# Attention steps whose 20 transposes go through VectorE's 32x32 blocks and DRAM

### Which function is being tuned?

```python
x = x + attn(layernorm(x))     # attn:
    h = rmsnorm(x, attn_norm_w)
    q, k, v, g = h @ q_w, h @ k_w, h @ v_w, h @ g_w
    q, k = rope(q) * DK ** -0.5, rope(k)
    o = chunk_retention(q, k, v)            # per head: masked, decayed q k^T v, and q S
    o = rmsnorm(o, gnorm_w) * silu(g)
    r = o @ o_w + x
    y = r + (silu(rmsnorm(r) @ gate) * (rmsnorm(r) @ up)) @ down_w
x = x + ffn(layernorm(x))      # silu(x @ w_gate) * (x @ w_up), 2 of 4 kept by size, @ w_down
```

### What was edited?

The transposes by TensorE stay only where a step has no time for another way: `h` of the first step and the output of the last. Elsewhere VectorE writes the source in blocks, turns its 32x32 blocks in place, one DMA stores the result to DRAM and four loads, one for each quarter of the partitions, put the blocks where they belong. SyncE's queue does this for q and k, ScalarE's for the output and `h`; there the engine itself waits for the store before it issues the loads. `h` is now made by VectorE straight from x. GpSimd makes the rows of k for the update (`keep_k`) and one more scalar. TensorE's order becomes Q, K, V, both halves of G, the output projection of the step before (even heads, then odd), the scores, q by the state, the update of the state, the masked scores by v.

```diff
+    qk_dram, on_dram = (nc.dram_tensor(n, (STEPS, 4, 32, 4, 2 * P), F32, kind="Internal").ap() for n in ("qk_dram", "on_dram"))
+    h_dram = nc.dram_tensor("h_dram", (STEPS, 4, 32, 4, P), F32, kind="Internal").ap()
...
+        def load_turned(eng, dst, src, landed):
+
+            for q in range(4):
+                eng.dma_start(dst[32 * q:32 * q + 32].rearrange("j (a n) -> j a n", a=4),
+                              src[:, :, q].rearrange("a j n -> j a n")).then_inc(landed, 16)
...
+            def turn_qk(t):
+                sp.wait_ge(qk_turn, 2 * t + 2)
+                sp.dma_start(qk_dram[t].rearrange("a j q n -> (a j) (q n)"), rs_flat).then_inc(qk_out, 16)
+                sp.wait_ge(qk_out, 16 * t + 16)
+                need(sp, qT_ok, t)
+                need(sp, kT_ok, t)
+                load_turned(sp, qkT, qk_dram[t], qkT_in)
...
             for t in range(STEPS - 3):
                 job = second_job(t + 1)
                 if job is not None:
                     store_job(job, 0)
                     load_raw_down(job)
+                turn_qk(t + 1)
                 store_x2(t)
-                load_x(t + 3)
...
                 if job is not None:
                     store_job(job, 1)
+                load_x(t + 3)
...
+            def keep_k(t):
...
+                pool.tensor_tensor(k_rows, rc[:, H:2 * H], decay.broadcast_to([P, H, DK]), ALU.mult).then_inc(k_ok, 1)
...
+            def turn_h(t):
+                act.wait_ge(h_turn, t)
+                act.dma_start(h_dram[t].rearrange("a j q n -> (a j) (q n)"), h_turned).then_inc(h_out, 16)
+
+            def land_h(t):
+                act.wait_ge(h_out, 16 * t)
+                act.wait_ge(hT_lo, t)
+                load_turned(act, hT_in_place, h_dram[t], hT_in)
+
+            def turn_on(t):
+                act.wait_ge(on_turn, 2 * t + 2)
+                act.dma_start(on_dram[t].rearrange("a j q n -> (a j) (q n)"), sc_flat).then_inc(on_out, 16)
+                act.wait_ge(on_out, 16 * t + 16)
+                need(act, onT_lo, 2 * t)
+                load_turned(act, onT, on_dram[t], onT_in)
...
             def step(t, first, last):
                 if not first:
-                    for j in range(2):
-                        act.wait_ge(onT_ps, 2 * t + j - 1)
-                        act.copy(onTh[:, 4 * j:4 * j + 4].rearrange("p h t -> p (h t)"), ps[:, 4 + j]).then_inc(onT_hi, 1)
+                    turn_on(t - 1)
...
+                else:
+                    on_round(t - 1)
...
-                if not last:
-                    make_h(t + 1)
...
                 if not last:
+                    turn_h(t + 1)
+                act.wait_ge(qkT_in, 64 * t + 64)
+                act.copy(qT.rearrange("p r (a i) -> p r a i", i=32), by_head(qkT)[:, 0:PAIRS]).then_inc(qT_ok, 1)
+                if not last:
+                    land_h(t + 1)
                     hT_round(t + 1)
...
+            def make_h(t):
+
+                dve.wait_ge(scale_ok, t + 1)
+                need(dve, h_turn, t - 1)
+                dve.tensor_scalar(h_rows.rearrange("p (q k j) -> p k q j", q=4, j=32),
+                                  xt[:].rearrange("p (k q j) -> p k q j", q=4, j=32), mv[:, 0:1], nrm[:, 6:7],
+                                  ALU.subtract, ALU.mult).then_inc(h_ok, 1)
+                dve.wait_ge(h_ok, t + 1)
+                need(dve, h_out, 16 * (t - 1))
+                dve.transpose(h_turned, h_rows).then_inc(h_turn, 1)
...
+                if not first:
+                    dve.wait_ge(on_turn, 2 * t)
                 dve.tensor_tensor(rc[:], qkp, cos.broadcast_to([P, 2 * H, DK]), ALU.mult).then_inc(rope_prod, 1)
...
-                if not first:
-                    onT_rest(2 * t)
                 dve.wait_ge(rope_prod, 3 * t + 3)
...
+                for a in range(2):
+                    dve.tensor_tensor(qk_blocks[:, :, 2 * a:2 * a + 2],
...
+                                      .broadcast_to([P, H, 2, 32]), ALU.mult).then_inc(qk_ok, 1)
+                if not last:
+                    aggregate()
+                for a in range(2):
+                    dve.wait_ge(qk_ok, 2 * t + 1 + a)
+                    dve.transpose(rs_flat[:, 512 * a:512 * a + 512], qk_flat[:, 512 * a:512 * a + 512]).then_inc(qk_turn, 1)
                 if first:
                     split_pieces(dve, 8, 12, False)
+                else:
+                    onT_rest(2 * t)
                 if not last:
-                    aggregate()
+                    make_h(t + 1)
+                dve.wait_ge(qkT_in, 64 * t + 64)
+                dve.tensor_copy(kT.rearrange("p r (a i) -> p r a i", i=32), by_head(qkT)[:, PAIRS:2 * PAIRS]).then_inc(kT_ok, 1)
...
+                    dve.tensor_tensor(on_blocks, sc[:].rearrange("p h (q i) -> p h q i", i=32),
+                                      heads.broadcast_to([P, H, 4, 32]), ALU.mult).then_inc(on_ok, 1)
+                    dve.wait_ge(on_ok, t + 1)
+                    for a in range(2):
+                        dve.transpose(sc_flat[:, 512 * a:512 * a + 512],
+                                      rs_flat[:, 512 * a:512 * a + 512]).then_inc(on_turn, 1)
...
             def step(t, b, first=False, last=False, cross=True, update=True):
...
                 project(1, K0, 512, 0, first).then_inc(qk_ps, 1)
                 if not first:
-                    pe.wait_ge(on_ok, t)
-                    onT_turn()
+                    pe.wait_ge(og_ok, t)
                 for j in range(2):
                     ins = project(2 + j, V0, 1024, 512 * j, first)
                 ins.then_inc(v_ps, 1)
+                for j in range(2):
+                    project(4 + j, G0, 1024, 512 * j, first).then_inc(g_ps, 1)
...
-                    out_project()
-                pe.wait_ge(qk_ok, t + 1)
-                qkv = qk[:].rearrange("p h d -> p (h d)")
-                for j in range(2 * PAIRS):
-                    ins = pe.transpose(ps[:, j // PAIRS, (j % PAIRS) * P:(j % PAIRS) * P + P],
-                                       qkv[:, j * P:j * P + P], ident)
...
-                project(4, G0, 1024, 0, first).then_inc(g_ps, 1)
-
+                    out_project(6, 2 * t)
+
+                pe.wait_ge(qT_ok, t + 1)
                 pe.wait_ge(kT_ok, t + 1)
...
-                project(5, G0, 1024, 512, first).then_inc(g_ps, 1)
-                if not last:
-                    hT_turn(t + 1)
...
```

More of the change, by code:

```diff
@@ L246, in build_program @@
             mv = sb(c1, "mv", [P, 2])
-            nrm = sb(c1, "nrm", [P, 6])
+            nrm = sb(c1, "nrm", [P, 7])
             oss = sb(c1, "oss", [P, H])
@@ L251, in build_program @@
             rc_flat, rs_flat = (a[:].rearrange("p h d -> p (h d)") for a in (rc, rs))
-            kT = rc_flat[:, 0:PAIRS * P].rearrange("p (r j) -> p r j", r=PAIRS)
-            x2 = rc_flat[:, PAIRS * P:PAIRS * P + D]
+            qk_flat, sc_flat = (a[:].rearrange("p h d -> p (h d)") for a in (qk, sc))
+            x2 = rc_flat[:, 0:D]
+            qT, kT = (rs_flat[:, PAIRS * P * i:PAIRS * P * (i + 1)].rearrange("p (r t) -> p r t", r=PAIRS) for i in range(2))
             h = rs_flat[:, 0:D]
+            qk_blocks = qk_flat.rearrange("p (q b i) -> p b q i", q=4, i=32)
+            on_blocks = rs_flat.rearrange("p (q b i) -> p b q i", q=4, i=32)
+            h_rows, h_turned, hT_in_place = sums[:, 2, 1], sums[:, 3, 0], sums[:, 2, 0]
+            onT, qkT = (sums[:, i].rearrange("p k t -> p (k t)") for i in range(2))
+            by_head = lambda a: a.rearrange("p (a b i) -> p b a i", a=4, i=32)
+            k_rows = sums[:, 3, 1].rearrange("p (h d) -> p h d", h=H)
         XCh = sb(ctx, "XCh", [P, 7, 2, TOK], F32R)
@@ L291, in build_program @@
         rstd_ok = sem("rstd_ok")
+        scale_ok = sem("scale_ok")
         x1_ok = sem("x1_ok")
         h_ok = sem("h_ok")
+        h_turn = sem("h_turn")
+        h_out = sem("h_out")
+        hT_in = sem("hT_in")
         hT_ps = sem("hT_ps")
@@ L300, in build_program @@
         qk_ok = sem("qk_ok")
-        qkT_ps = sem("qkT_ps")
+        qk_turn = sem("qk_turn")
+        qk_out = sem("qk_out")
+        qkT_in = sem("qkT_in")
+        qT_ok = sem("qT_ok")
         kT_ok = sem("kT_ok")
-        qT_ok = sem("qT_ok")
+        k_ok = sem("k_ok")
         v_ps = sem("v_ps")
@@ L316, in build_program @@
         on_ok = sem("on_ok")
+        on_turn = sem("on_turn")
+        on_out = sem("on_out")
+        onT_in = sem("onT_in")
         onT_ps = sem("onT_ps")
@@ L557, in store_res @@
                 sp.dma_start(dst[:, SUB * half:SUB * half + SUB], res[:, half]).then_inc(res_out[half], 16)
+            turn_qk(0)
+            load_x(2)
             for t in range(STEPS - 3):
@@ L572, in _ @@
                     store_job(job, 1)
+                load_x(t + 3)
+            turn_qk(STEPS - 2)
             sp.wait_ge(x2_out, 16 * (STEPS - 3))
@@ L576, in _ @@
             store_x2(STEPS - 3)
+            turn_qk(STEPS - 1)
             sp.wait_ge(g_ps, 2 * STEPS)
```

(140 more changed lines are left out.)

16 lines of the change are left out of this document (4 added, 12 removed).

### What did one profiled run look like?

One profiled execution on the slowest core, in us unless ns is written; L12 is line 12 of the kernel. 1 busy time (PEld: TensorE's weight loads), 2 busy tenths in 40 slices (PEclk: granted clock), 3 DMA queues, 4 the chain that ended last, 5 costly groups with the idle time before them and its releaser, 6 DMA issues. The chain is left out here.

```text
span 2606.3 us, 33359 instructions
## 1 busy us (share of the span) xinstructions
PE 2569.8 (99%) x12792; PEld 2125.6 (82%) x12792; DVE 1607.3 (62%) x2256; ACT 758.9 (29%) x1104; POOL 874.3 (34%) x886
## 2 busy tenths in 40 slices
PE   7999999999999999999999999999999999999999
PEld 6888888888888888888887887888788788878887
DVE  6555445545455466655656546775887687676667
ACT  4333333333333332211213112222322322232222
POOL 1244434444444313424334233222222322222223
PEclk9999999999999999999999999999999999999999
DMA  5133333444544429779688696775577568645654
GB/s 168 66 118 129 123 139 113 120 126 128 134 113 126 128 98 328 248 254 307 219 294 267 241 304 217 274 258 206 210 268 240 198 226 289 220 169 222 236 196 137
DMA packets 286025, 511.94 MB, mean 196 GB/s; under 512 B 132944, under 2 KB 181200, under 8 KB 272080
## 3 DMA queue, kind: packets, MB, share of 16 engines
q1 hardware_dynamic: 285904, 510.35, 57.7%
HBM read 406.73 MB, written 103.55 MB: 196 GB/s over the span
## 5 line engine op out<-in xcount | busy, mean ns | idle before, releaser
L430 PE MATMUL ps<-XCh,WU 128*128 128x512 f32 x1512 | 589.6, 390 | 8.0 <-DVE U L1300 5.4
L431 PE MATMUL ps<-XCl,WU 128*128 128x512 f32 x1512 | 588.3, 389 | 0.0
L432 PE MATMUL ps<-XCh,WU 128*128 128x512 f32 x1512 | 588.3, 389 | 0.0
L740 POOL TENSOR_TENSOR hh<-C 128x512 f32<-128x512 f32 x108 | 152.1, 1408 | 805.0 <-ACT C L936 805.0
L731 POOL TENSOR_TENSOR UTl<-hh,UTh 128x512 fp32r<-128x512 f32 x216 | 294.6, 1384 | 337.0 <-ACT UTh L899 337.0
L430 PE MATMUL ps<-WD,UTh 128*128 128x512 f32 x864 | 338.4, 392 | 11.0 <-DVE res L1236 9.8
L430 PEld LDWEIGHTS ps<-XCh,WU 128*128 128x128 f32 x1512 | 283.8, 188 | 71.7 <-DVE U L1300 7.1
L432 PE MATMUL ps<-WD,UTl 128*128 128x512 f32 x864 | 337.4, 391 | 0.0
L431 PE MATMUL ps<-WD,UTh 128*128 128x512 f32 x864 | 337.4, 390 | 0.0
L432 PEld LDWEIGHTS ps<-XCh,WU 128*128 128x128 f32 x1512 | 283.8, 188 | 58.8
L431 PEld LDWEIGHTS ps<-XCl,WU 128*128 128x128 f32 x1512 | 283.9, 188 | 58.6
(11 more groups left out here) (137 smaller groups left out, 3766.4 us busy)
## 6 DMA issues: line engine op xcount, KB each, us to landing
WU<-wu_dram SPq DMA_DIRECT2D x108, 1792.0 KB, 7.3
WD<-wd_dram SPq DMA_DIRECT2D x216, 512.0 KB, 5.3
xT_dram<-stage SPq DMA_DIRECT2D x56, 256.0 KB, 5.0
stage<-xT_dram SPq DMA_DIRECT2D x56, 256.0 KB, 8.7
xt<-L_attn_hidden_states SPq DMA_DIRECT2D x32, 256.0 KB, 2.6
x_dram<-rc SPq DMA_DIRECT2D x32, 256.0 KB, 2.0
wu_dram<-stage SPq DMA_DIRECT2D x64, 128.0 KB, 2.2
wu_dram<-bl SPq DMA_DIRECT2D x64, 128.0 KB, 2.1
```

The source lines that it names most:

```text
L430: pe.matmul(dst, lh, rh, start=start, stop=False, skip_group_check=True)
L431: pe.matmul(dst, lh, rl, start=False, stop=False, skip_group_check=True)
L432: return pe.matmul(dst, ll, rh, start=False, stop=stop, skip_group_check=True)
L740: pool.tensor_tensor(hh[:, s % 2, u, 1], C21[:], C22[:], ALU.mult).then_inc(hh2_ok, 1)
```

### How long did it take before?

| | |
|---|---|
| time, median of 3 runs | 2608.76 us (2605.42 to 2613.22) |
| the profiled execution | 2608.08 us, span 2606.3 us |
| TensorE busy | 2569.8 us, 99% of the span |
| VectorE, ScalarE, GpSimd busy | 1607.3, 758.9, 874.3 us |
| HBM read and written | 406.73 and 103.55 MB |

### What did the forecast say?

TensorE was taken to bound the attention steps without a gap. About 65 us saved over 31 steps, half lost to about 1 us of stall a step, left 33 us won: 2575 us, range 2540 to 2640.

### Faster or slower?

New time over old: 1.0426, so slower.

The changed kernel takes 2721.22 us (median of 4 runs, 2716.3 to 2729.96), beside 2610.99 us for the kernel before on the same chip: a ratio of 1.0426, 95% interval 1.0402 to 1.0449. It is slower by about 110 us; 2575 us were forecast, and the range ended at 2640. The profiled execution has a span of 2728.2 us.

A forecast was written before the change was run, and what follows sets the result against it.

The forecast's parts named there:

- what TensorE saves: In nearly every attention step twenty transposes of 0.1 us leave TensorE: 2.0 to 2.2 us, about 65 us over 31 steps.
- VectorE's passes as such hide: Added work must hide in each step; turning `on` adds about 1.4 us and turning `qk` 1.4 us.
- the sum: Path `on`, rope, `qk`, turning, scores: `qk` turned at about 465.4, trip and copy done at 472.8, TensorE arriving at 473.5.
- 1 us of stall: At the scores TensorE waits about 1 us in a step, half of the gain, so 33 us are won.
- a way to end slower: Round trips sharing SyncE's queue and DMA engines with weight stores stall each step 3.3 us: 2645 us; slower 0.26.
- the size of a trip: For q and k: store 2.6 us, four loads issued 0.5 us apart, the last landing after 2.2 us.
- this rivalry: SyncE's queue is itself busy with weight stores while the q and k trip runs; no size of its own.

### Why was the prediction wrong?

The main cause of the outcome: the turned output, and q with k, come back from DRAM some 7 to 9 us after they are turned, `h` after 6 to 10 us, and TensorE stands for one or another of them in each step. With the three trips left out and every pass and order kept, the kernel took 2560.22 us instead of 2721.22; the trips cost 161 us, and they swallow a saving of some 50 us against the 2610.99 us of the kernel before.

**Right: what TensorE saves.** The prediction said 2.0 to 2.2 us a step for the twenty transposes that go. With the trips left out the later steps, 14 to 29, took 26.9 us instead of 29.4. It is also right that VectorE's passes as such hide: those of the turning of `qk` end 14.5 us into a step, where the sum had 14.0.

**Wrong, and the step that failed: one path was summed where TensorE waits for three tensors.** The prediction followed q and k to the scores, found TensorE and the copy of q nearly level there, and put 1 us of stall into each step, so that half of the gain was left. On that path the forecast was near: in one of the later steps TensorE stood 1.44 us for q, and over all steps 39.3 us, beside some 31 us forecast. But the longest wait was for the output, 63.1 us in all, and the output's trip, on ScalarE's queue, was in no term; the 14.2 us for `h` were in none either. Taking one chain away moved the stand to another. With the output's trip alone left out the waits for q and `h` rose to 69.1 and 25.4 us, and 2684.05 us were left; so part of the stall for q is hidden behind that for the output, and that the forecast was near on this path is in part luck: the copy of q came 24.7 us into the step and not 21.4. With the trip of q and k alone left out the wait for the output rose to 71.5 us, and 2671.87 us were left. That run also shows that `h` hangs for the most part on q: ScalarE issues the loads of `h` only behind its copy of q, and with q's trip gone the wait for `h` fell to 3.2 us.

The prediction did name a way to end slower: round trips beside the weight stores that land so late that each step stalls 3.3 us, with 2645 us. The way was right and the price too low. Spread over 31 steps the 110 us are about 3.5 us each, and with the saving of 2.1 us that was eaten up about 5.6 us of stall and slow clock a step.

**Wrong: the size of a trip beside the weights.** For q and k the sum had 6.7 us from the store to the landing, by transfers of 512 and 128 KB in the trace before (its terms give 6.3, which changes nothing). That fits a step without a weight job: the last needs 6.6 us for the store, the wait for it and the four loads, up to the copy.

```profile
1046.06 0.34 SPq L500 DMA_DIRECT2D qk_dram<-rs  x1
1048.65 1.74 SPq L460 DMA_DIRECT2D sums<-qk_dram  x4
...
1052.70 0.62 ACT L916 COPY rs<-sums 128x512 f32<-128x512 f32 x1 [2.96 <-DMA sums<-qk_dram]
```

Beside the jobs that store the later MLPs' weights it took 7.3 us in the mean in the steps 4 to 13 and 9.0 in the later ones, where the store also waited up to 1.7 us for its queue. The prediction named this rivalry in words and gave it no term of its own. The output's trip took 9.2 and 7.9 us in the same two stretches. The Trainium skill, page "DMA: Bandwidth & Descriptors", section "Anatomy of one DMA — SWDGE (gpsimd) path", puts a fixed cost of about 2.0 us on each transfer, most of it the receipt of the write, for a path other than the two queues used here; the trace is near it, as loads of 64 KB landed in 2.0 us and stores of 512 KB in 2.6 us in the median on ScalarE's queue. By that page two transfers that wait for each other pay it twice, an estimate of 4 us.

With the weight stores of the later jobs made contiguous the trip of q and k fell from 9.0 to 7.7 us, but the output's rose from 7.9 to 9.5 us, the wait for it to 91.3 us, and the time stayed at 2718.38 us.

**Not seen: a load that waits behind a later store.** With the output projection moved to the end of TensorE's projections, the sum x2 is made late in the step, and SyncE's queue, which waits for x2 in order, issues the next job's raw weights only behind it. ScalarE then stood 6.1 us for them ahead of the squares of the output norm, in the steps 4 to 13. The squares began 2.5 us after the outputs were there, and the output's trip with them. With these loads put ahead of that store these steps fell from 34.0 to 30.4 us, the later ones from 31.9 to 30.4, and the kernel to 2671.75 us: about 50 of the 110 us. Why the later steps won is not shown. The trips raise the price of the late loads: without the trips, and with the loads still in their late place, the steps 4 to 13 took 28.8 us beside 26.9 for the later ones, so there the late loads cost at most 1.9 us a step and not 3.6.

**Not seen: the clock.** Behind a stand of 3.5 us ahead of the output projection thirteen matmuls began 0.44 us apart instead of 0.23, at the lower of the clock's two levels (1.2 instead of 2.4 GHz). In the steps 4 to 13 this cost 1.4 to 3.0 us a step on top of the stand. The granted clock was 0.92 in the stretch of these steps, 0.98 with the raw weights early, 1.00 without trips.

**Left out: the ends.** In the first step the store of q and k waits 5.2 us behind the issue of 2 MB of weight loads and its loads are issued only 7.1 us after it, and TensorE stands 8.1 us for q. Up to the first mask 13.9 us are lost; 5.3 of them are lost without the trips as well, and how those come about was not traced. In the last two steps 14 us are lost. In step 30 VectorE first takes the statistics of the next stage's rows, which SyncE loads only behind the trip of q and k; the mask of the scores came after them, and TensorE stood 11.5 us. That the order of these passes is the cause there is read from the trace and was not tried by itself.

What stays open is how the 161 us divide between the bare length of the trips and their company of weight transfers. With the early loads and the contiguous stores together the kernel took 2665.14 us, still 1.0195 of the time before.

### What carries over to other kernels?

Before work goes from a full engine to a round trip through memory, draw every chain that the engine waits for in a step, with the trip's two transfers, the issue of each load and what stands ahead of it in its queue, and compare each with the work that can stand in between. In this case shortening one chain moved the stand to another, so a mend of one shows only as far as the others have room. Look as well at what else a changed order moves: here a store that waited for a late result held up the loads behind it in its queue. The Trainium skill, page "VectorE: DVE Perf Modes", section "Rules for kernel authors", advises TensorE for a 128x128 transpose if PSUM will do as its destination; this case agrees, as a transpose cost TensorE 0.1 us, and the trip through DRAM that took the place of eight of them had 6.6 us of latency at its shortest and 7 to 9 us in most steps.

### What did the hardware show that was not expected?

Four loads of 128 KB took 1.7 to 2.6 us to issue from one queue (1.74 at 1048.65, 2.57 at 325.91), as much as a transfer's own landing. ScalarE issues the output's trip and waits for its store in its own program, and did nothing else meanwhile: in one of the steps 4 to 13 it made no pass for 8.68 us, up to the copy of V behind these loads. For the first 3.4 us of these the turned output was not there yet; the other 5.3 are the store, the wait for it and the issue of the loads. And TensorE's clock fell behind stands of a few us: behind the 3.49 us at 333.76 it was at the lower level for some 5.7 us, while the matmuls without trips ran at a granted clock of 1.00 throughout both stretches. It did not fall behind every such stand: with the raw weights early, the matmuls behind 3.23 us at 253.61 began 0.23 us apart as before.
